# Two-layer decoder block on one core: the second norm aggregated in two groups, shared feed-forward pieces shifted ahead of the routing search, and four of the held up units placed before the expert loop

### Which function is being tuned?

```python
# x: [16, 112, 256] f32;  D = 256, H = 512, E = 16 experts, K = 2, S = 2 shared
def _layernorm(x, axis=-1, eps=1e-05):
    m = jnp.mean(x, axis=axis, keepdims=True)
    v = jnp.var(x, axis=axis, keepdims=True)
    return (x - m) / jnp.sqrt(v + eps)

def _L0_ffn_ref(x, gate_w, gate_b, ew1, ew3, ew2, sw1, sw3, sw2):
    ...
    flat = x.reshape(-1, Dx)
    N = flat.shape[0]
    logits = flat @ gate_w
    scores = jax.nn.softmax(logits.astype(jnp.float32), -1) + gate_b
    _, topi = jax.lax.top_k(scores, K)
    weights = jnp.take_along_axis(logits, topi, axis=-1) * ROUTE_SCALE
    capacity = math.ceil(N * K / n_experts * 1.25)
    def per_expert(gid, w1, w3, w2):
        ...
        vals, idx = jax.lax.top_k(wm, capacity)
        valid = assigned[idx]
        y = _swiglu(flat[idx], w1, w3, w2) * jnp.where(valid, vals, 0.0)[:, None]
        return (idx, y)
    idxs, ys = jax.vmap(per_expert)(jnp.arange(n_experts), ew1, ew3, ew2)
    out = jnp.zeros_like(flat).at[idxs.reshape(-1)].add(ys.reshape(-1, Dx))
    shared = jax.vmap(lambda w1, w3, w2: _swiglu(flat, w1, w3, w2))(sw1, sw3, sw2)
    return (out + shared.mean(0)).reshape(Bx, Tx, Dx)

x = x + _L0_xattn_ref(_layernorm(x), ctx_1024, ctx_1024, ...)
x = x + _L0_ffn_ref(_layernorm(x), ...)
x = x + _L1_xattn_ref(_layernorm(x), ctx_1024, ...)
x = x + _L1_ffn_ref(_layernorm(x), ...)
```

### What was edited?

The norm's statistics are aggregated in two groups of tiles. For the second norm these are tiles 0 to 11, aggregated by VectorE and raised to the power -1/2 by GpSimd inside the cross-attention, and tiles 12 to 15, aggregated in the routed block behind the first eight normalizations. For the first norm they are tiles 0 to 3 and 4 to 15, so that its aggregation is seven operations more. FIRST_PIECE goes from 3 to 5: four pieces stand ahead of the first count and a fifth between it and the unit list; VectorE finishes two more of them inside its serial chain, and the search and the counts behind it go with pieces two further on, so that none is left over when the slots are known. Four of the eight held up units are placed between chunk 2 and the expert loop, and the loop waits for the last of them to be multiplied. Behind the loop, the first two tiles of the next layer's rows are added and normalized between the held down tiles, no longer between the up units.

```diff
--- before.py
+++ after.py
@@ -32,9 +32,11 @@
 
 
 
-    FIRST = 4
-
-    def __init__(self, sb, sem, tag, rows, tiles, width):
+    STEPS = 4
+
+    def __init__(self, sb, sem, tag, rows, groups, width):
+        tiles = groups[-1][1]
+
         def column(name):
             return sb(f"{name}_{tag}", [rows, tiles])
         self.stats = sb(f"stats_{tag}", [rows, tiles, 6])
@@ -43,38 +45,33 @@
         self.stats_ready = sem(f"stats_ready_{tag}")
         self.step = sem(f"ln_step_{tag}")
         self.rstd_ready = sem(f"rstd_ready_{tag}")
-        self.tiles, self.width = tiles, width
+        self.groups, self.width = groups, width
 
     def tile_stats(self, dve, x_all, b):
         dve.bn_stats(self.stats[:, b, :] if isinstance(b, int) else self.stats[:, bass.ds(b, 1), :].rearrange("t a s -> t (a s)"),
                      x_all[:, b, :]).then_inc(self.stats_ready, 1)
 
-    def aggregate(self, dve):
-
-        dve.wait_ge(self.stats_ready, self.tiles)
-        dve.tensor_tensor(self.mean_sum[:], self.stats[:, :, 1], self.stats[:, :, 4], ALU.add)
-        dve.tensor_tensor(self.mean_diff[:], self.stats[:, :, 1], self.stats[:, :, 4], ALU.subtract)
-        dve.tensor_tensor(self.m2[:], self.stats[:, :, 2], self.stats[:, :, 5], ALU.add).then_inc(self.step, 1)
-        dve.wait_ge(self.step, 1)
-        dve.tensor_scalar(self.mean[:], self.mean_sum[:], 0.5, None, ALU.mult)
-        dve.scalar_tensor_tensor(out=self.diff2[:], in0=self.mean_diff[:], scalar=0.25, in1=self.mean_diff[:], op0=ALU.mult,
+    def aggregate(self, dve, group):
+        lo, hi = self.groups[group]
+        c, s = slice(lo, hi), self.STEPS * group
+        dve.wait_ge(self.stats_ready, hi)
+        dve.tensor_tensor(self.mean_sum[:, c], self.stats[:, c, 1], self.stats[:, c, 4], ALU.add)
+        dve.tensor_tensor(self.mean_diff[:, c], self.stats[:, c, 1], self.stats[:, c, 4], ALU.subtract)
+        dve.tensor_tensor(self.m2[:, c], self.stats[:, c, 2], self.stats[:, c, 5], ALU.add).then_inc(self.step, 1)
+        dve.wait_ge(self.step, s + 1)
+        dve.tensor_scalar(self.mean[:, c], self.mean_sum[:, c], 0.5, None, ALU.mult)
+        dve.scalar_tensor_tensor(out=self.diff2[:, c], in0=self.mean_diff[:, c], scalar=0.25, in1=self.mean_diff[:, c], op0=ALU.mult,
                                  op1=ALU.mult).then_inc(self.step, 1)
-        dve.wait_ge(self.step, 2)
-        dve.scalar_tensor_tensor(out=self.var[:], in0=self.m2[:], scalar=1.0 / self.width, in1=self.diff2[:], op0=ALU.mult,
+        dve.wait_ge(self.step, s + 2)
+        dve.scalar_tensor_tensor(out=self.var[:, c], in0=self.m2[:, c], scalar=1.0 / self.width, in1=self.diff2[:, c], op0=ALU.mult,
                                  op1=ALU.add).then_inc(self.step, 1)
-        dve.wait_ge(self.step, 3)
-        dve.tensor_scalar(self.var[:], self.var[:], EPS, None, ALU.add).then_inc(self.step, 1)
-
-    def power_first(self, pool, minus_half):
-        pool.wait_ge(self.step, 4)
-        self.power(pool, minus_half, slice(0, self.FIRST))
-
-    def power_others(self, pool, minus_half):
-        self.power(pool, minus_half, slice(self.FIRST, self.tiles))
-
-    def power(self, pool, minus_half, tiles):
+        dve.wait_ge(self.step, s + 3)
+        dve.tensor_scalar(self.var[:, c], self.var[:, c], EPS, None, ALU.add).then_inc(self.step, 1)
+
+    def power(self, pool, minus_half, group):
+        pool.wait_ge(self.step, self.STEPS * (group + 1))
+        tiles = slice(*self.groups[group])
         pool.tensor_tensor(self.rstd[:, tiles], self.var[:, tiles], minus_half[0:self.var.shape[0], tiles], ALU.pow).then_inc(self.rstd_ready, 1)
-
 
 def cross_attention(nc, x_all, ident, minus_half, ln, ln_next, k_dram, q_dram, m_dram, ctxT_dram, x, ctx_1024, Wq, b_q, Wk, b_k, Wv, b_v, Wo, b_o):
 
@@ -284,7 +281,7 @@
             pool.memset(v_sb[:], 1.0).then_inc(cleared, 1)
             for c in range(4):
                 pool.wait_ge(x_loaded[c], 16)
-            ln.power_first(pool, minus_half)
+            ln.power(pool, minus_half, 0)
             pool.wait_ge(ln.rstd_ready, 1)
 
             def norm_x(r):
@@ -305,9 +302,11 @@
                 if is_batch(b + 3):
                     norm_x(b + 3)
                 if b == FIRST_BODY:
-                    ln.power_others(pool, minus_half)
+                    ln.power(pool, minus_half, 1)
                     pool.wait_ge(w_loaded, W_DMAS * 16)
                     pool.wait_ge(ln.rstd_ready, 2)
+                if b == ln_next.groups[0][1] + 1:
+                    ln_next.power(pool, minus_half, 0)
             bodies(body)
 
         @block.scalar
@@ -381,7 +380,8 @@
             for b in range(B):
                 dve.wait_ge(x_loaded[b // 4], 16)
                 ln.tile_stats(dve, x_all, b)
-            ln.aggregate(dve)
+            for group in range(2):
+                ln.aggregate(dve, group)
 
             def low_part(r, k):
 
@@ -446,6 +446,8 @@
                     if j == PROJECT_AT + 2 and is_batch(b - 1):
                         dve.wait_ge(x1_ready, b)
                         ln_next.tile_stats(dve, x_all, b - 1)
+                        if b == ln_next.groups[0][1]:
+                            ln_next.aggregate(dve, 0)
             bodies(body)
 
         @block.tensor
@@ -613,7 +615,8 @@
     UNITS = SHARED * FC
 
     PIECES = UNITS + CHUNK_TILES
-    FIRST_PIECE = 3
+    FIRST_PIECE = 5
+    HELD_EARLY = UNITS // 2
     ROUNDS = 2
 
     with ExitStack() as stack:
@@ -843,21 +845,24 @@
                         act.wait_ge(hidden_e_ready, FC * u + f - 1)
                     act.activation(gated_e[:, f % 2], psum[:, up_banks(f)[0], 0:UNIT], ACT.Silu).then_inc(gated_e_ready, 1)
 
+            for u in range(HELD_EARLY):
+                gate(HELD, u)
             copy_rowsT(0)
             act.wait_ge(list_ready, 1)
             with act.Fori(0, pairs_held(act)) as i:
                 for p in range(2):
                     gate_unit(2 * i + p)
                     copy_rowsT(2 * i + p + 1)
-            for u in range(UNITS):
+            for u in range(HELD_EARLY, UNITS):
                 gate(HELD, u)
 
         @block.vector
         def _(dve):
-            ln.aggregate(dve)
             dve.wait_ge(ln.rstd_ready, 1)
             for b in range(B):
-                if b == ln.FIRST:
+                if b == ln.groups[1][0] - CHUNK_TILES:
+                    ln.aggregate(dve, 1)
+                if b == ln.groups[1][0]:
                     dve.wait_ge(ln.rstd_ready, 2)
                 ins = dve.tensor_scalar(xn[:, b, :], x_all[:, b, :], ln.mean[:, b:b + 1], ln.rstd[:, b:b + 1], ALU.subtract, ALU.mult)
                 ins.then_inc(xn_ready, 1)
@@ -923,6 +928,7 @@
                 dve.wait_ge(route_step, step[0])
                 then(dve.tensor_reduce(weight[k][:], keyed[:], AX, ALU.add))
             then(dve.tensor_tensor(chosen[:], choice[0][:], choice[1][:], ALU.add))
+            finish(TOP)
 
             then(dve.tensor_tensor(keyed[:], chosen[:], logits[:], ALU.mult))
             then(dve.tensor_scalar(flat(route_a), flat(chosen), -1.0, -NONE, ALU.add, ALU.mult))
@@ -960,6 +966,7 @@
             then(dve.tensor_tensor(position[:], earlier[:], later[:], ALU.subtract))
             then(dve.scalar_tensor_tensor(out=position[:], in0=position[:], scalar=own[:], in1=later[:], op0=ALU.mult, op1=ALU.add))
             ask(dve.tensor_scalar(place[:], unit_row[:], position[:], None, ALU.is_equal))
+            finish(TOP + 1)
 
             then(dve.tensor_scalar(picked[:], unit_row[:], units_held[:], None, ALU.is_lt))
             then(dve.tensor_reduce(later[:], picked[:].rearrange("t (e k) -> t e k", k=2)[:, :, 0], AX, ALU.add))
@@ -1087,20 +1097,18 @@
                         copy_result(i, a, 0)
                 copy_resultT(b)
                 copy_result(i, b, 1)
-            for u in range(UNITS):
+            for u in range(HELD_EARLY, UNITS):
                 gate(HELD, u)
-                if u == UNITS // 2:
-                    encoder.add(dve, 0, weight, x_all)
-                    encoder.tile_stats(dve, 0, x_all)
-                if u == UNITS // 2 + 1:
-                    encoder.add(dve, 1, weight, x_all)
-                    encoder.tile_stats(dve, 1, x_all)
-                if u == UNITS // 2 + 2:
-                    encoder.norm(dve, 0, x_all)
             for k in range(CHUNK_TILES):
                 add_shared(HELD, k)
                 if k == 0:
-                    encoder.norm(dve, 1, x_all)
+                    encoder.add(dve, 0, weight, x_all)
+                    encoder.tile_stats(dve, 0, x_all)
+                if k == 1:
+                    encoder.add(dve, 1, weight, x_all)
+                    encoder.tile_stats(dve, 1, x_all)
+                    encoder.norm(dve, 0, x_all)
+            encoder.norm(dve, 1, x_all)
 
         @block.tensor
         def _(pe):
@@ -1187,8 +1195,9 @@
 
             pe.wait_ge(w_loaded, 3 * 16)
             for i in range(SEARCH_CHUNKS * PIECES):
```

(14 more changed lines are left out.)

### What did one profiled run look like?

How to read it: one execution, slowest core, us unless ns; L and a number is a source line. 1 busy time by engine, 2 the same in 40 slices (tenths; PEclk the granted TensorE clock), 3 DMA queues, 4 the chain that set the end, 5 groups by cost and what they waited for, 6 DMA issues and landing times. The chain is left out here.

```text
span 944.0 us, 18033 instructions
## 1 busy us (share of the span) xinstructions
PE 844.0 (89%) x6059; PEld 653.0 (69%) x6059; DVE 518.3 (55%) x1392; ACT 320.0 (34%) x941; POOL 260.7 (28%) x409
## 2 busy tenths in 40 slices
PE   2689999999998967799997999999889999999995
PEld 1467887888886843363756999995567777777774
DVE  3365666666666545878421333333257776777653
ACT  1134555555554533001010221221024544445443
POOL 8100101101100020000272000003055877768643
PEclk9589999999999979899998999999969999999998
DMA  7787687687676039840011787784122222222200
GB/s 185 197 198 193 167 196 197 168 196 198 162 179 144 4 113 374 265 96 1 9 36 41 236 286 258 256 284 113 54 74 75 75 86 79 65 79 73 61 11 11
DMA packets 111484, 129.65 MB, mean 137 GB/s; under 512 B 35417, under 2 KB 91899, under 8 KB 111295
## 3 DMA queue, kind: packets, MB, share of 16 engines
q1 hardware_dynamic: 107520, 123.36, 46.0%
q0 software_dynamic: 3072, 5.06, 2.2%
q10 hardware_dynamic: 816, 0.26, 0.1%
HBM read 91.35 MB, written 39.59 MB: 139 GB/s over the span
## 5 line engine op out<-in xcount | busy, mean ns | idle before, releaser
L407 DVE TENSOR_REDUCE neg_max<-psum 112x1 f32<-112x375 f32 x256 | 127.8, 540 | 45.0 <-PE psum L502 44.6
L352 ACT ACTIVATE probsT<-psum 125x448 f32<-125x448 f32 x192 | 98.2, 548 | 82.0 <-PE psum L514 81.6
L502 PE MATMUL psum<-k_pack,q_pack 96*112 96x376 f32 x256 | 105.4, 420 | 16.5 <-DMA q_pack<-q_parts_dram 14.5
L1490 POOL TENSOR_TENSOR x_less<-x3n,bd_rows 112x256 f32<-112x256 f32 x128 | 95.0, 775 | 4.4 <-DVE x3n L1675 4.4
L514 PE MATMUL psum<-q_pack,k_pack 98*125 98x224 f32 x384 | 83.4, 276 | 0.6 <-ACT probsT L352 0.6
L1558 ACT ACTIVATE diff<-diff 112x256 f32<-112x256 f32 x128 | 52.0, 410 | 85.7 <-DVE diff L1682 85.7
L514 PEld LDWEIGHTS psum<-q_pack,k_pack 98*125 98x125 f32 x384 | 69.7, 189 | 4.1 <-ACT probsT L352 1.0
L300 POOL TENSOR_TENSOR x_bo<-x_all,bo_rows 112x256 f32<-112x256 f32 x16 | 11.7, 730 | 215.8 <-DVE x_all L426 215.8
L502 PEld LDWEIGHTS psum<-k_pack,q_pack 96*112 96x112 f32 x256 | 46.8, 184 | 32.1 <-DMA q_pack<-q_parts_dram 19.6
L788 POOL DMA_INDIRECT expert_slots<-xn_b,slot x32 | 30.4, 950 | 123.1 <-DVEq L1054 113.6
L827 ACT ACTIVATE gated<-psum_b 128x448 f32<-128x448 f32 x32 | 17.4, 543 | 135.4 <-PE psum_b L1164 135.3
(11 more groups left out here) (280 smaller groups left out, 1687.3 us busy)
## 6 DMA issues: line engine op xcount, KB each, us to landing
k_pack<-k_parts_dram SPq DMA_DIRECT2D x48, 375.0 KB, 5.8
k_parts_dram<-k_parts SPq DMA_DIRECT2D x16, 750.0 KB, 4.9
w1e<-in_L_ffn_ew SPq DMA_DIRECT2D x20, 512.0 KB, 4.0
w3e<-in_L_ffn_ew SPq DMA_DIRECT2D x20, 512.0 KB, 5.0
w2e<-in_L_ffn_ew SPq DMA_DIRECT2D x20, 512.0 KB, 6.0
ctx_sb<-in_ctx SPq DMA_DIRECT2D x16, 375.0 KB
ctxT_dram<-ctxT SPq DMA_DIRECT2D x16, 375.0 KB, 5.8
ctxT_c<-ctxT_dram SPq DMA_DIRECT2D x16, 375.0 KB, 3.1
```

The lines of the kernel that those rows point to most:

```text
L352: act.activation(probsT[:, n // UNITS_Q % QUADS, n % UNITS_Q], turned_bank(n), ACT.Exp).then_inc(exp_ready, 1)
L407: dve.tensor_reduce(neg_max[:, r % 2, h:h + 1], score_bank(n)[:, 0:S], AX, ALU.max, negate=True).then_inc(rowmax_ready, 1)
L502: pe.matmul(score_bank(n)[:, 0:SE], q_pack[0:PACK, r % RING, h // PER_GROUP, h % PER_GROUP], k_pack[0:PACK, r % RING, h // PER_GROUP], sta ...
L1490: pool.tensor_tensor(x3_less[:, e], x3n[:], w.bd2_rows[:, e], ALU.subtract).then_inc(s["x3_less_ready"], 1)
```

### How fast was the old version?

| | |
|---|---|
| time, median of 3 runs | 945.96 us (944.07 to 950.09) |
| the profiled execution's own time; its span | 945.72 us; 944.0 us |
| busy, share of the span | TensorE 844.0 us (89%), VectorE 518.3 (55%), ScalarE 320.0 (34%), GpSimd 260.7 (28%) |
| 322 to 362 us: norm, turning, logits (and the last 21 us of attention) | TensorE busy 30.99 of 40.00 us, granted clock 0.87 |
| 362 to 376 us: top-2 choice | TensorE 9.89 of 14.00 us, VectorE 11.86, clock 1.00 |
| 376 to 446 us: unit list and search | TensorE 61.09 of 70.00 us, VectorE 56.68, clock 0.95 |
| 446 to 509 us: slot numbers, scatter, chunk 2 | TensorE 58.17 of 63.00 us, GpSimd 30.40, clock 0.99 |
| 509 to 639 us: expert loop | TensorE 124.04 of 130.00 us, clock 0.98 |
| 639 to 678 us: held chunk | TensorE 37.71 of 39.00 us, clock 1.00 |

### What did the forecast say?

VectorE's serial chain, then the scatter, set when expert rows arrive, while TensorE idles 4.8 and 4.5 us. Saving 12.0 us, less 1.7 us later loop start, 0.4 and 0.7 us, gives 9.2 us less: 936.8 us, between 933.5 and 942.

### Faster or slower?

Run time went down by 1.3%.

The changed kernel takes 930.42 us (median of 4 executions, 929.81 to 932.56), the kernel before 945.02 us on the same chip (942.74 to 950.09). The ratio is 0.9874, 95% interval 0.9838 to 0.9909: it is faster by 1.3%, more than forecast.

A forecast was written before the change was run, and what follows sets the result against it.

The forecast's parts named there:

- 12.0 us removed behind the loop: Behind the expert loop: four of the eight held up units go, taking 12.0 us of TensorE work away.
- 11.8 us of room: Ahead of the expert loop: 7.0 us freed by two pieces pulled forward plus 4.8 us idle take nearly all 12.0 us.
- 0.5 us for the overhang and the loop's new wait together: At the expert loop's start: held work exceeding the room, with the wait for the last multiply, costs 0.5 us.
- Two multiplies in the serial chain cost 1.1 us: VectorE's serial chain: two multiplies of 0.62 us enter, some of the second shadowed by a wait, costing 1.1 us.
- 0.7 us at the search's end from a down tile's wait: Near the search's end: a down tile waits for its chunk's last multiply, an estimated 0.7 us.
- 0.6 us from the norm's split: Ahead of the logits: earlier aggregation readies rows about 2 us sooner, counted as 0.6 us because of the gate's bias load.
- The loop's start 1.7 us later: Expert loop's start: the terms ahead of it together delay it by 1.7 us, leaving 10.3 us of the 12.0 saved.
- The expert loop's length: Inside the expert loop: the prediction gave no term for a change in its length.
- The last normalization behind the last held tile costs 0.4 us: Behind the expert loop: the last normalization now stands behind the last held tile and costs 0.4 us.
- 0.7 us for more aggregations in the attention: In the attention: the extra aggregations of the norm cost perhaps 0.7 us.
- The strongest way to a slower kernel: Behind the loop: results' landing and gathering outlast the shorter cover, stalling TensorE, with a late scatter: 948 us; slower chance 0.05.

### Why was the prediction right in its mechanism and wrong in its size?

The main cause of the outcome is that 12.0 us of held ups moved from behind the expert loop into a stretch where TensorE stood idle. The behind-loop part fell from 38.83 to 27.11 us, and the loop started only 1.69 us later, counted from the attention's end, and was itself 1.90 us shorter. That is 11.9 us of the 14.6 us between the medians (945.02 and 930.42 us); the rest lies mostly in the attention, and its cause stays open. With the held units left in place and all else of the change made, the kernel took 945.02 us against 944.26 for the one before, ratio 1.0001. With the held units in front but the two pieces left where they were, it took 936.74 us against 945.21, 8.5 us less, where the whole change gave 14.6 us: the pieces pulled forward make the last part of the room. The whole gain needs both parts.

The forecast was 936.8 us with a range of 933.5 to 942, and 930.42 us was measured. What failed are terms of the sum. The attention was to be 0.7 us longer and was 2.9 us shorter, which no run explains; the expert loop was carried over unchanged and was 1.9 us shorter, because the clock no longer fell ahead of it; and the terms for the loop's start were off one by one and came out right only by luck. Point by point:

- **12.0 us removed behind the loop: right.** The held ups last 12.03 us less.
- **11.8 us of room, nearly all of it fits: right.** With all of the change made but no held up in front, TensorE stood idle for 11.8 us ahead of the rows. With four in front, the rows were turned 45.30 us behind the first scatter in place of 45.24, so the held ups overhang by 0.1 us at most.
- **0.5 us for the overhang and the loop's new wait together: mis-sized, the wait alone was 1.3 us.** The wait for the last held multiply stands ahead of TensorE's load of the pair count, so that load and the loop's entry, which ran in the shadow of ScalarE's copy before, are exposed: 2.61 us from the turning to the first expert matmul, 1.35 before. With the load put ahead of the wait it was 1.73 us. The time doesn't show it: 930.47 us in place of 930.42.
- **Two multiplies in the serial chain cost 1.1 us: nearly right.** From the copy of the logits to the search it took 22.68 us and now 23.46, 0.8 more.
- **0.7 us at the search's end from a down tile's wait: mis-sized, it was 0.15 us.** That is what the stretch behind the search's last marks grew by, 2.25 to 2.40 us. The search became 1.37 us longer all the same, but at its head: one round took 3.12 us in place of 1.93, since a half piece ahead of its count ran at the granted clock 0.55. The norm's split alone, with the pieces where they were, has a search of 64.39 us in place of 62.97, and the change without the split one of 64.16 us: either part brings the low clock into the search.
- **0.6 us from the norm's split: mis-sized, it was 2.0 us.** The forecast saw that TensorE's first turning is released by the load of the gate's bias, and 0.68 us came there. It missed the second turning, which in the kernel before waited for the eighth normalized tile. VectorE had to wait for GpSimd's second power before the fifth. The first of these rows of the timeline before shows it:

```profile
349.97 1.41 PEld L1112 LDWEIGHTS psum_b<-ident,xn_b 112*128 112x128 f32 x8 [0.98 <-DVE xn_b L862]
349.97 1.75 PE L1112 MATMUL psum_b<-ident,xn_b 112*128 112x112 f32 x8 [0.64 <-ACT xnT_b L816]
```

  After, 16 turnings run as one block of 3.46 us. The TensorE row puts the wait down to ScalarE's copy; the weight load beside it waited longer, and for VectorE. Yet little of the 2 us reached the end when the split was made alone (943.31 us against 944.26, ratio 0.9995, interval 0.9971 to 1.002), as the search's clock took 1.4 us back.
- **The loop's start 1.7 us later: right in sum, 1.69 us, and that is luck.** Two errors cancel: the norm gave 1.4 us more, and the search's clock and the loop's entry took it.
- **The expert loop's length: the step that was missing.** The forecast carried it over unchanged, and it fell from 127.50 to 125.60 us. In the kernel before, TensorE waited 4.8 us for the rows, the clock fell to 0.50 and stayed there for the loop's first matmuls, 9 of them in 2.20 us where the changed kernel ran 20. With dummy matmuls in that wait, and nothing else changed, the loop took 125.33 us at the clock 1.00, and the kernel 942.31 us against 944.26 (interval of the ratio 0.9961 to 0.9999). So closing this gap was worth its 4.8 us and 2 us more. The Trainium skill (TensorE: Matmul & The Clock Gate, What's actually happening) says of the clock that "the default state is throttled, and activity releases the throttle"; the traces agree, with the clock at 0.50 behind the idle stretch and at 1.00 behind the dummy matmuls. The Trainium skill (TensorE: Matmul & The Clock Gate, HAM oscillation — how this bites in real kernels) describes how waits for loads throw the engine back to the slow state each time; the trace before agrees at this place, where the clock is 0.50 from 509.4 to 513 us behind the wait for the rows.
- **The last normalization behind the last held tile costs 0.4 us: right,** 12.03 us less of ups against 11.72 us less of the stage, 0.31 lost.
- **0.7 us for more aggregations in the attention: this step failed.** The attention ended at 339.75 us in place of 342.65, 2.9 us earlier. That isn't the split's doing: with the split undone and the rest of the change kept, it ended at 338.90 us, and with the split alone at 341.59. Over the eight profiled executions it ended between 338.90 and 343.30 us; TensorE's waits for the packed queries were 14.5 us before and 11.6 after, and 9.9 us in the earliest one; what shortens them no run shows.
- **The strongest way to a slower kernel, that landing and gathering the results would no longer be covered, did not happen.** VectorE's first addition of gathered rows started at 651.20 us, right behind the first held tile's, and TensorE's down tiles ran through in 13.98 us.

In the profiled spans the forecast is short by 6.7 us: 3.6 in the attention, 1.9 in the loop, 1.1 in the second layer and 0.1 in the rest. (In the times 0.9 us of the miss is the start of the sum: 945.96 us, the median of three executions, where four gave 945.02.) The first stays open. In the four kernels with held units in front, the attention ended at 338.90 to 340.56 us, and in the four without at 341.45 to 343.30. The medians say the same: with held units in front they differ from that of the kernel before by 1.9 to 2.8 us more than the stretch between attention and second layer explains, and in the other three variants that stretch explains them within 0.5 us. So it is hardly chance, yet the held units put no instruction into the attention, and no run here was made to find the cause. The second layer took 264.9 to 271.3 us from its first matmul. The three longest, that of the kernel before among them with 266.88 us, had a second stretch at the lower clock (there from 702 to 709 us); the changed kernel, with 265.81 us, had none. What puts it there is open too.

### What carries over to other kernels?

Work taken from a stage that TensorE bounds pays only as far as there is idle time to put it into: find that time, measure it, and pull other work out of it until what is moved fits; here the held units without the room gave 8.5 of 14.6 us, and the room alone gave nothing. Price an idle stretch of TensorE of a few microseconds with the granted clock of the stretch behind it as well as with its own length, and when work goes into a serial chain beside TensorE, look whether a matmul at the lower clock stands ahead of the chain's next count. And put loads of loop counts ahead of a new wait, not behind it: here that shortened the loop's entry by 0.9 us, though not the kernel by anything that could be told.

### What did the runs show of the hardware that was not expected?

- Dummy matmuls in a 4.8 us wait made the loop behind it 2.2 us shorter (125.33 us in place of 127.50), with the clock at 1.00 in place of 0.50 at its head.
- A shorter gap can do the same: with the norm's split undone, TensorE had 2.6 us between the turning of the rows and the loop, of which it was busy for under half a microsecond, and the clock was 0.55 from 510.7 to 512 us and 0.50 from 512 to 514. With the split, a gap of 2.61 us at the same place left it at 1.00. So in these two traces the gap's length alone does not tell; the loop was 127.66 us in the one and 125.60 us in the other.
- The same half piece of 448 columns took 1.67 us at the clock 1.00 and 3.10 us at 0.55, and one such in front of a count stretched a VectorE round from 1.93 to 3.12 us.
